# Adding up, norm, gates and the experts' scatters as one stream over groups of seven node tiles, with a fixed region of rows for each expert

**Profiler page.** How to read it: one execution, slowest core, us unless ns; L and a number is a source line. 1 busy time by engine, 2 the same in 40 slices (tenths; PEclk the granted TensorE clock), 3 DMA queues, 4 the chain that set the end, 5 groups by cost and what they waited for, 6 DMA issues and landing times. The chain is left out here.

```text
span 3387.6 us, 51805 instructions
## 1 busy us (share of the span) xinstructions
PE 2611.1 (77%) x12660; PEld 2039.9 (60%) x12661; DVE 2516.3 (74%) x5225; ACT 1278.1 (38%) x2901; POOL 1996.0 (59%) x2065
## 2 busy tenths in 40 slices
PE   6999588889898889888888888888810160499992
PEld 3444366777777667767677777676600160499991
DVE  5888588888888888888888888888836761244444
ACT  3555044444444444444444444444300120144440
POOL 1222677777777777777777777777715407433330
PEclk8999799999999999999999999999955555799996
DMA  7443789999999998998999989988824305322226
GB/s 202 134 136 132 244 270 279 277 283 292 276 280 288 282 277 275 278 282 278 294 279 280 279 283 281 279 276 281 279 71 140 102 12 174 117 71 71 72 71 237
DMA packets 389620, 737.97 MB, mean 218 GB/s; under 512 B 53413, under 2 KB 272209, under 8 KB 376148
## 3 DMA queue, kind: packets, MB, share of 16 engines
q1 hardware_dynamic: 247780, 352.63, 35.5%
q0 software_dynamic: 120496, 364.69, 32.7%
q10 hardware_dynamic: 21312, 20.29, 1.8%
HBM read 527.38 MB, written 211.09 MB: 218 GB/s over the span
## 5 line engine op out<-in xcount | busy, mean ns | idle before, releaser
L717 POOL DMA_INDIRECT arena<-q_d,arena x832 | 799.5, 961 | 253.6 <-issue 243.9
L715 POOL DMA_INDIRECT arena<-kv_d,arena x832 | 797.6, 959 | 254.7 <-issue 244.1
L794 PE MATMUL banks<-arena 128*128 128x256 f32 x3328 | 793.1, 391 | 48.6 <-DMA arena<-in_edge_cols 30.8
L794 PEld LDWEIGHTS banks<-arena 128*128 128x128 f32 x3328 | 650.2, 198 | 144.6 <-issue 22.3
L820 PE MATMUL banks<-arena 128*128 128x273 f32 x1664 | 511.8, 436 | 44.4 <-ACT arena L927 29.6
L927 ACT ACTIVATE arena<-banks 128x273 f32<-128x273 f32 x832 | 321.0, 397 | 263.4 <-PE banks L820 244.9
L820 PEld LDWEIGHTS banks<-arena 128*128 128x128 f32 x1664 | 297.4, 203 | 196.4 <-ACT arena L927 142.8
L1049 DVE TENSOR_TENSOR arena<-arena,banks 128x1024 f32<-128x1024 f32 x208 | 252.6, 1214 | 139.1 <-DMA arena<-q_d,arena 130.3
L1540 POOL DMA_INDIRECT y_d<-arena x105 | 127.2, 1211 | 279.1 <-DVE arena L1851 267.9
L351 PE MATMUL banks<-arena 128*128 128x512 f32 x588 | 267.6, 605 | 10.2 <-ACT arena L395 4.7
L1051 DVE TENSOR_TENSOR banks<-arena,banks 128x1024 f32<-128x1024 f32 x208 | 255.6, 1229 | 7.2
(11 more groups left out here) (276 smaller groups left out, 3984.9 us busy)
## 6 DMA issues: line engine op xcount, KB each, us to landing
part_d<-arena SPq DMA_DIRECT2D x104, 1092.0 KB, 8.7
arena<-in_edge_cols SPq DMA_DIRECT2D x104, 1024.0 KB
slot_d<-arena SPq DMA_DIRECT2D x105, 136.0 KB
arena<-slot_d SPq DMA_DIRECT2D x105, 136.0 KB
arena<-kv_d,arena POOLq DMA_INDIRECT x832
arena<-q_d,arena POOLq DMA_INDIRECT x832
kv_d<-arena SPq DMA_DIRECT2D x49, 256.0 KB
arena<-y_d SPq DMA_DIRECT2D x7, 1792.0 KB, 10.0
```

Source lines behind the costliest of these rows:

```text
L715: eng.indirect_dma_start(kv[b][:, t], None, kv_d, bass.IndirectOffsetOnAxis(src_c[b][:, t:t + 1].bitcast(I32), 0)).then_inc(done, 16)
L717: eng.indirect_dma_start(q[b][:, t], None, q_d, bass.IndirectOffsetOnAxis(dst_c[b][:, t:t + 1].bitcast(I32), 0)).then_inc(done, 16)
L794: mm = eng.matmul(E_ps[h][:, t * D:(t + 1) * D], ea[b][:, c, e:e + P], we[:, c], start=c == 0, stop=c == KD - 1)
```

**Old kernel.**

- median of 3 runs: 3393.49 us (3390.02 to 3398.55)
- the profiled execution: 3389.53 us, span of its profile 3387.6 us
- busy over the span: PE 77%, DVE 74%, POOL 59%, ACT 38%
- 0 to 2485 us (prepare, edges_and_mix): POOL 1686 us busy, DVE 2109, PE 2148; granted clock 0.95
- POOL gathers of kv_d and q_d in it: 832 of each, 961 and 959 ns, and 0.30 us idle before each, put down to issue
- 2485 to 2545 us (merge): POOL 10 us busy, DVE 15, PE 4; granted clock 0.55
- 2545 to 2960 us (experts ahead of the slots): PE 99 us busy, DVE 206, POOL 180; granted clock 0.50 to 0.60
- 2960 to 3330 us (slots): PE 360 us busy; granted clock 0.99
- 3330 to 3388 us (last phase): DVE 28 us busy; DMA 307 GB/s

**Computes.**

```python
xn = _layernorm(x)
x = x + gnn(xn, edges) + mix(xn)      # gnn: softmax over the edges of each destination, 8 heads of 32 channels
xf = _layernorm(x)
probs = softmax(xf @ gate_w + gate_b)             # 8 experts
top2_vals, top2_idx = top_k(probs, 2)
cw = zeros((N, 8)).at[arange(N)[:, None], top2_idx].add(top2_vals)
for e in range(8):
    h = gelu(xf @ W1[e] + b1[e], approximate=False)      # 256 -> 512
    acc = acc + cw[:, e, None] * (h @ W2[e] + b2[e])     # 512 -> 256
return x + acc
```

**Modification.** merge leaves room at the end of the arena for the gathered rows of all 49 tiles, and POOL gathers the first 28 tiles' rows there during merge. In experts, adding up, norm, gates, choice, places and scatters of a group of seven tiles follow one another in a pipeline over the seven groups, unrolled; the sums stay where the rows were gathered. The normalising is done once, on ACT instead of twice on DVE, and the weights of the two parts are divided by the denominator before they multiply the messages. Each expert has a fixed region of 6,400 rows in slot_d, so a row's place needs only the counts of the groups before it. The slots' emptying during edges_and_mix is gone; eight copies of an empty block behind the last row of each expert take its place, and a table tells SP at which row each slot begins. The experts' weights are loaded in the course of the stream.

```diff
--- before.py
+++ after.py
+REGION = NP + P
+EMPTY = NE * REGION
+EARLY = 4
...
-        slot_d = dram("slot_d", [SLOTS * P, XROW])
+        slot_d = dram("slot_d", [EMPTY + P, XROW])
...
+        work = ARENA - NT * ROW
+        rows = arena[:, work:].rearrange("p (t c) -> p t c", t=NT)
+        stage(merge, ident, Carve(arena, work), (next_cols, next2_cols), rows, last_i, part_d, extra_d)
...
-            def empty_slots(t):
-                eng.dma_start(slot_d[bass.ds(t * P, P), :], no_row).then_inc(slots_out, 16)
...
+            for t in range(EARLY * MACRO):
+                eng.indirect_dma_start(rows[:, t], None, part_d, bass.IndirectOffsetOnAxis(last_i[:, t:t + 1], 0))\
+                   .then_inc(rows_got, 16)
+
             hold(eng, index_made, 1, passed)
             for c in range(RUN):
                 hold(eng, res_ready, c + 1, passed)
                 eng.indirect_dma_start(extra_d, bass.IndirectOffsetOnAxis(to_i[:, c:c + 1].bitcast(I32), 0),
                                        row[:, c], None, bounds_check=NP - 1, oob_is_err=False).then_inc(res_out, 16)
             eng.wait_ge(res_out, 16 * RUN)
+            eng.wait_ge(rows_got, 16 * EARLY * MACRO)
...
+            def load(m):
+                eng.dma_start(ext[m % 2], rows_as_tiles(extra_d)[:, tiles_of(m), :]).then_inc(ext_in[m % 2], 16)
+
+            def load_x1(m):
+                eng.dma_start(x1, rows_as_tiles(x1_d)[:, tiles_of(m), :]).then_inc(x1_in, 16)
+
+            def load_weights(e):
+                eng.dma_start(w1[:, e * KD:(e + 1) * KD], W1[e].rearrange("(k p) n -> p k n", p=P)).then_inc(loaded, 16)
+                eng.dma_start(w2[:, e * HC:(e + 1) * HC], W2[e].rearrange("(k p) n -> p k n", p=P)).then_inc(loaded, 16)
+
+            load(0)
+            load_x1(0)
             eng.dma_start(gw, gate_w.rearrange("(k p) n -> p k n", p=P)).then_inc(gates_in, 16)
             eng.dma_start(gb, over_partitions(gate_b)).then_inc(gates_in, 16)
-
-            def step(m, b, u):
-                if seen(m, 2):
-                    eng.wait_ge(chain, STEPS * (m - 1))
-                    eng.wait_ge(kept, m - 1)
-                eng.dma_start(ext[b], rows_as_tiles(extra_d)[:, bass.ds(m * MACRO, MACRO), :]).then_inc(ext_in[b], 16)
-                eng.dma_start(x1[b], rows_as_tiles(x1_d)[:, bass.ds(m * MACRO, MACRO), :]).then_inc(ext_in[b], 16)
-
-            drive(eng, step, MACROS)
-
-            eng.wait_ge(routed, 1)
...
-                eng.dma_start(w2[:, e * HC:(e + 1) * HC], W2[e].rearrange("(k p) n -> p k n", p=P))\
-                   .then_inc(loaded, 16)
+            load(1)
+            eng.wait_ge(no_row_made, 2)
+            eng.dma_start(slot_d[EMPTY:EMPTY + P, :], no_row).then_inc(emptied, 16)
+            eng.wait_ge(made, 6)
+            eng.wait_ge(emptied, 16)
+            for m in range(1, MACROS):
+                eng.wait_ge(x2_ready, m)
+                load_x1(m)
+                if m + 1 < MACROS:
+                    load(m + 1)
+                load_weights(m - 1)
+            for e in range(MACROS - 1, NE):
+                load_weights(e)
...
-            for b in range(4):
-                eng.wait_ge(sent[b], 32 * ((NT + 3 - b) // 4))
...
+            eng.wait_ge(tails_ready, 1)
+            for e in range(NE):
+                tail = eng.value_load(tail_i[0:1, e:e + 1].bitcast(I32), min_val=0, max_val=EMPTY - P)
+                eng.dma_start(slot_d[bass.ds(tail, P), :], slot_d[EMPTY:EMPTY + P, :]).then_inc(tails_out, 16)
+            eng.wait_ge(routed, 1)
+            eng.wait_ge(tails_out, 16 * NE)
+            for b in range(3):
+                eng.wait_ge(sent[b], SENDS * ((MACROS + 2 - b) // 3))
+
             def turn(s, b, u):
+                at = eng.value_load(slot_row[0:1, bass.ds(s, 1)].bitcast(I32), min_val=0, max_val=EMPTY)
                 if seen(s, 4):
                     hold(eng, y_ready, s - 3, passed)
                     hold(eng, y_at_ready, s - 3, passed)
-                eng.dma_start(slot[b], slot_d[bass.ds(s * P, P), :]).then_inc(slot_in[b], 16)
+                eng.dma_start(slot[b], slot_d[bass.ds(at, P), :]).then_inc(slot_in[b], 16)
...
+            for t in range(EARLY * MACRO, (EARLY + 1) * MACRO):
+                eng.indirect_dma_start(rows[:, t], None, part_d, bass.IndirectOffsetOnAxis(last_i[:, t:t + 1], 0))\
+                   .then_inc(row_in[0], 16)
...
-            def step(m, b, u):
-                if seen(m, 2):
-                    eng.wait_ge(chain, STEPS * (m - 1))
-                    eng.wait_ge(kept, m - 1)
-                eng.tensor_copy(at[b].bitcast(I32), last_i[:, bass.ds(m * MACRO, MACRO)]).then_inc(at_ready, 1)
-                hold(eng, at_ready, m + 1, passed)
+            eng.affine_select(out=ahead_of, in_=ones, compare_op=ALU.is_gt, fill=0.0, base=0, pattern=[[1, P]],
+                              channel_multiplier=-1).then_inc(made, 1)
+            eng.memset(inner[:, :, 0:1], 0.0).then_inc(made, 1)
+
+            for t in range((EARLY + 1) * MACRO, NT):
+                eng.indirect_dma_start(rows[:, t], None, part_d, bass.IndirectOffsetOnAxis(last_i[:, t:t + 1], 0))\
+                   .then_inc(row_in[t // MACRO - EARLY], 16)
+
+            for m in range(MACROS):
+                hold(eng, placed, m + 1, passed)
                 for t in range(MACRO):
-                    eng.indirect_dma_start(row[b][:, t], None, part_d, bass.IndirectOffsetOnAxis(
-                        at[b][:, t:t + 1].bitcast(I32), 0), bounds_check=EP - 1, oob_is_err=False)\
-                       .then_inc(row_in[b], 16)
-
-            drive(eng, step, MACROS)
-
-            def scatter(i, b, u):
-                hold(eng, staged, i + 1, passed)
-                for n in range(2):
-                    eng.indirect_dma_start(slot_d, bass.IndirectOffsetOnAxis(send_at[b][:, n:n + 1].bitcast(I32), 0),
-                                           send[b], None, bounds_check=SLOTS * P - 1, oob_is_err=False)\
-                       .then_inc(sent[b], 16)
-
-            drive_slots(eng, scatter, NT)
+                    for n in range(2):
+                        eng.indirect_dma_start(
+                            slot_d, bass.IndirectOffsetOnAxis(to_i[m % 3][:, n, t:t + 1].bitcast(I32), 0),
+                            xs[m % 3][:, t], None).then_inc(sent[m % 3], 16)
...
+            def columns_of(m, g):
+                n = PAIRS * m + g
+                eng.wait_ge(xf_ready, MACRO * m + pairs_of(g)[-1] + 1)
+                if n >= 2:
+                    eng.wait_ge(xfT_sb, n - 1)
+                for j, t in enumerate(pairs_of(g)):
+                    for c in range(KD):
+                        k = KD * j + c
+                        mm = eng.transpose(T[n % 2][:, k * P:(k + 1) * P], xs[m % 3][:, t, c * P:(c + 1) * P], ident[:])
+                mm.then_inc(xfT_ps, 1)
+
+            def gates(m, g):
+                n = PAIRS * m + g
+                eng.wait_ge(xfT_sb, n + 1)
+                if g == 0 and m >= 2:
+                    eng.wait_ge(shifted, m - 1)
+                for j, t in enumerate(pairs_of(g)):
+                    for c in range(KD):
+                        mm = eng.matmul(L[m % 2][:, t * NE:(t + 1) * NE], xfT[n % 2][:, KD * j + c], gw[:, c],
+                                        start=c == 0, stop=c == KD - 1)
                 mm.then_inc(gate_ps, 1)
 
...
+            def count(m):
+                eng.wait_ge(sel_ready, m + 1)
+                eng.matmul(counts[m % 2][:, 0:MACRO * NE], ones, flat(hit), start=True, stop=True)
+                eng.matmul(counts[m % 2][:, MACRO * NE:2 * MACRO * NE], ahead_of, flat(hit), start=True, stop=True)\
+                   .then_inc(counts_ps, 1)
+
+            for m in range(MACROS + 1):
+                for g in range(PAIRS):
+                    if m < MACROS:
+                        columns_of(m, g)
+                        if g:
+                            gates(m, g - 1)
+                if m < MACROS:
+                    gates(m, PAIRS - 1)
+                if m:
+                    count(m - 1)
...
-            def keep_rows(m, b):
-                eng.wait_ge(x2_ready, m + 1)
-                eng.activation(acc[:, bass.ds(m * MACRO, MACRO), :], row[b][:, :, 0:D], ACT.Copy).then_inc(kept, 1)
-
-            def weigh_parts(m, b, u):
+            def weigh_parts(m):
                 eng.wait_ge(diffs, 2 * m + 2)
-                eng.activation(w.rearrange("p t h -> p (t h)"), d.rearrange("p t h -> p (t h)"), ACT.Exp, scale=SCALE)\
-                   .then_inc(weights, 1)
-                if seen(m):
-                    keep_rows(m - 1, 1 - b)
-
-            drive(eng, weigh_parts, MACROS)
-            keep_rows(MACROS - 1, (MACROS - 1) % 2)
-            eng.wait_ge(mom_ready, 1)
-            eng.activation(std, moments[:, :, 1], ACT.Sqrt, bias=eps[:]).then_inc(std_ready, 1)
-
...
-            eng.wait_ge(shifted, 1)
```

(261 more changed lines are left out.)

204 lines of the change are left out of this document (42 added, 162 removed).

**Estimate beforehand.** No engine was taken as the bound where the change acts: phases wait for one another, 361 us. A first product near 2766 us saves 159 us, merge may lose 3: 3393.5 - 156 = 3237 us, range 3212 to 3268 us.

**After the run.** Faster: a run takes 3.9% less time than it did.

The changed kernel takes 3260.22 us (3258.42 to 3263.44, 4 runs), the kernel before 3394.46 us beside it (3390.02 to 3398.55, 4 runs): a ratio of 0.9609, 95% interval 0.9593 to 0.9625. That is 134 us less, where 156 us less were forecast.

What follows compares the result with a forecast made beforehand.

Steps and rivals of the forecast that it cites:

- One stream remains, and its parts sum to a first product near 2766 us: Experts, from about 2558 us: one pipelined stream brings the first expert product near 2766 us instead of 2924.8, saving 159 us.
- Turns of 14, 19 and then five times 21.5 us: DVE's time per group in the stream, estimated: first places found near 2595 us, the last near 2716 us.
- POOL ends last because DVE slows its scatters by 0.4 us each: Scatters in the stream: six groups at 23.5 us, the last 18; POOL ends near 2754 us, rows landed near 2759 us.
- The gathers in merge fit into POOL's idle time but may delay merge by 3 us: Merge stage: 28 gathers fit into POOL's idle time there, at a possible cost of 3 us.
- The emptying's removal gives nothing: Edge stage: POOL's 1,664 gathers set the pace, some 2,100 us; the slots' emptying is off that path, given nothing.
- The feared loss: Slot loads: row numbers read on SP delay 105 loads, giving back 168 us, ending near 3405 us; slower given 0.02.

**Why the prediction was right, and by how much it missed.**

The main cause of the 134 us won is that the scatters of the nodes' rows, 98 of them at 1.28 us on POOL, run under the other work instead of behind it. With the scatters alone put back behind the stream the kernel took 3358.3 us, 98 us more than the changed one's 3260.2 us. That is one run, but its trace agrees: 95.2 us of the 137.7 us won between the start of merge and the first expert product are theirs, and taking them out of the stream made it no shorter (181.3 us against 181.6 us). The rest, 42.5 us in that stretch, is all else in the change together: norm, gates and choice under adding up, the single normalising on ACT, one wide DVE operation less, less what the gathers in merge cost. That follows from subtraction; no run parts it.

- **"One stream remains, and its parts sum to a first product near 2766 us": the mechanism held, the size was 26 us off.** The product came at 2792.2 us.
- **"Turns of 14, 19 and then five times 21.5 us": this is the term that was mis-sized.** They took 14.8, 26.3 and five times 26.2 us. DVE's own work in a group, 26.25 us less 6.13 us of waiting, is 20.1 us, close to what was summed. But the sum counted DVE alone. The stream is a loop over three engines: the scales on DVE, the norm on ACT, transposes and gates on PE, in PE's queue behind them the counts of the group before, then the places on DVE, which stand ahead of the next group's wide operations. It took 11.2 us through ACT and PE and 15.1 us through DVE. The last places were found 181.6 us after the stream's start instead of 158 us. With the counts put ahead of the gate products, the same instructions in another order on PE, the period fell to 20.2 us and the kernel to 3232.0 us, 28 us less. The Trainium skill's page "PSUM — Partial Sum Buffer", in "Engine vs sequencer instructions", says that matmuls start and complete in program order. The trace agrees: the counts' operands were ready at 2634.2 us and they began at 2641.9 us, behind the gate products.
- **"POOL ends last because DVE slows its scatters by 0.4 us each": POOL did end last, the slowing was overrated.** The scatters took 1.14 us on average against 0.98 us before, 0.16 us more, because only the four that fall beside a group's wide operations took 1.6 to 2.0 us, and nearly all others 0.97 us. A group's 14 took 21.1 us with their gaps, not 23.5 us. Either is less than the 26.3 us after which the next places came, so POOL kept up, and ended 30.9 us after the last places where 38 us were forecast. Landing and the first slot's load took 5.9 us instead of 12. These two made up 13 us of what the slower stream cost, so the total came nearer to the forecast than its largest term did; that was luck. In the kernel with the earlier counts the term does bind: there DVE finds places every 20.2 us, POOL's 98 scatters run back to back for 143.2 us, and they end 33.1 us after the last places.
- **"The gathers in merge fit into POOL's idle time but may delay merge by 3 us": right in kind, too small.** They held up merge's own load, so that its DVE work began 8.2 us later. Without them this delay was gone, and POOL had slack in the stream to gather all 49 tiles. The kernel took 3247.9 us, 12 us less. Of that 5.9 us lie between merge's start and the first product; 4.6 us lie ahead of merge, where the work is the same, and are not explained.
- **"The emptying's removal gives nothing": right, within 4 us.** With it put back the kernel took 3260.3 us, 129.8 us less than the kernel before beside it, where the changed one took 134.2 us less.
- **The feared loss, over 1.6 us more for each slot from the row number read on SP, did not come.** From the first product to the end the profiled executions took 462.8 us before and 464.6 us after.

The account closes for the profiled executions: they differ by 130.8 us where 156 us were forecast, 25 us less. The stream started 15.8 us later than forecast, 12.8 us more than the 3 us allowed (merge began 5.0 us later, and its DVE work 8.2 us later still); the stream to its last places took 23.6 us more, the rest up to the product 13.2 us less, and the slots and the last phase 1.8 us more: together 25.0 us.

**What to carry to other kernels.**

When phases become a pipeline, its pace can be the way around all engines that a group has to take before the next may go on, and not the busiest engine's sum: here it was 26.3 us against 20.1 us of DVE and 21.1 us of POOL. Write down for each engine the order in which it takes the groups, and look where a short instruction of one group stands behind long ones of the next. Move such an instruction to where its operands become ready: here that was worth 28 us and no instruction more or less, and then POOL's scatters were the limit. An idle engine is not a free place for transfers if the stage around it waits for a load of its own: 28 gathers in such a gap held merge up by 8.2 us, and the kernel reached its first product 5.9 us sooner from merge's start without them.

**What the runs showed of the hardware.**

POOL's indirect transfers are slowed by some operations of DVE and not by others. One that began beside adding up's 128x1792 operations, which read two operands from SBUF and take 2.02 us each, took 1.6 to 2.5 us; beside DVE's short operations and the norm's statistics it took 0.97 us; and in the edge stage, where the wide DVE operations on the page each have an operand or the result in the banks or are a reduction, the mean stayed at 0.96 us, and in none of the six traces did one take over 1.35 us. The Trainium skill's page "SBUF — State Buffer", in "SBUF: two separate sides", has DVE and GpSimd contend for a shared port pair when a DVE operation with two SBUF inputs meets a GpSimd operation that reads SBUF; these traces agree as far as they go, no run here took an operand out of SBUF to test it.

Indirect transfers also held up a plain load. SP's load of the tiles' last rows in merge took 15.7 us to issue alone, and 21.7 us with POOL's 28 gathers beside it; with the gathers gone it took 15.7 us again.

One thing stays open. In the four kernels with gathers in merge, that stage began at 2498.7 to 2503.3 us, and in the two without at 2493.7 and 2494.1 us, though the edge stage ahead of it is the same, or in one pair differs only by the emptying. The edge stage's 1,664 gathers were busy for 1597.1 us in both kernels without, and for 1603.2 to 1604.7 us in the four with: about that much lies in their own durations. No run explains why, and with one profile of each it is not shown to be an effect of the gathers in merge.
